# The two numerator products of a chunked mLSTM on 64x64 tiles of TensorE, with the causal block left out and two operations moved

### Which function is being tuned?

```python
x_c = silu(conv(x_t));  x_skip = x_c @ W_skip.T + b_skip
q = x_c @ W_q.T + b_q;  k = (x_c @ W_k.T + b_k) / 8;  v = x_t @ W_v.T + b_v
i_pre, f_pre = soft_cap(x_c @ W_i.T + b_i), soft_cap(x_c @ W_f.T + b_f)
def step(carry, inp):                    # over the 512 tokens
    m_t = max(ft + m, it); ie = exp(it - m_t); fe = exp(ft - m_t + m)
    c = fe * c + ie * outer(vt, kt);  n = fe * n + ie * kt
    return (c, n, m_t), (c @ qt) / max(sum(n * qt), 1.0)
h = sigmoid(x_t @ W_o.T + b_o) * hs
out = (layernorm_per_head(h) + x_skip) * silu(r_t)
result = x + (out @ W_down.T + b_down + xn) + channel_mix(xn)
```

### Which lines change?

The state product (from_state) and the weighted values (numerators) are cut into products of 64 contraction rows by 64 queries. The state product, whose two heads of a pair lie on partitions 0 to 63 and 64 to 127, becomes four products for each pair of heads. The weighted values become three products for each head (keys 0 on queries 0, keys 0 on queries 1, keys 1 on queries 1); the block of later keys on earlier queries, which is all zero after the mask, is not multiplied. The order of these products swaps rows and banks between two passes, with waits on two new semaphores. The scores move ahead of the skip product and the k transposes directly behind it (and behind the transposes of x), and VectorE weighs the scores ahead of q_decayed and skip in both tiles.

```diff
--- before.py
+++ after.py
@@ -627,6 +627,8 @@
         sc_emptied = [sem(f"sc_emptied{j}") for j in range(2)]
         masked = sem("masked")
         num_filled = sem("num_filled")
+        rows_swapped = sem("rows_swapped")
+        state_applied = sem("state_applied")
         num_emptied = sem("num_emptied")
         state_reset = sem("state_reset")
         cols_ready = sem("cols_ready")
@@ -829,6 +831,8 @@
                     mm = pe.matmul(bank, lhs[1], w[0][:, k, :], start=False, stop=k == nk - 1)
                 mm.then_inc(filled, 1)
 
+            block_of = [slice(0, T // 2), slice(T // 2, T)]
+
             def scores(b, h, c):
 
                 t = slice(c * T, (c + 1) * T)
@@ -859,21 +863,43 @@
                     pe.wait_ge(state_reset, b + 1)
                 pe.wait_ge(num_emptied, t + 1)
                 pe.wait_ge(q_dec_ready, t + 1)
+                settle(pe, pe_settled)
                 for j in range(PAIRS):
-                    for i in range(2):
-                        p = slice(HD * i, HD * (i + 1))
-                        pe.matmul(num_ps[:, i, j * HW:(j + 1) * HW], q_dec[p, j, :], state[p, j, :],
-                                  start=j == 0, stop=False, skip_group_check=True)
+                    for i, t2 in ((0, 0), (1, 1), (0, 1), (1, 0)):
+                        p, q = block_of[i], block_of[t2]
+                        mm = pe.matmul(num_ps[q, i, j * HW:(j + 1) * HW], q_dec[p, j, q], state[p, j, :],
+                                       start=j == 0, stop=False, skip_group_check=True)
+                mm.then_inc(state_applied, 1)
+
+            def weighted_values(c, i, j, keys, queries):
+
+                hd = 2 * j + i
+                p, q = block_of[keys], block_of[queries]
+                return pe.matmul(num_ps[q, i, j * HW:(j + 1) * HW], dec[c][p, i, j, q],
+                                 v_sb[p, hd * HW:(hd + 1) * HW], start=False, stop=True, skip_group_check=True)
 
             def numerators(kind, b, h, c):
 
                 emptied(kind, b, ("v", h, c))
                 for i in range(2):
                     pe.wait_ge(sc_emptied[i], sc_free(b, h, c, 1, i))
-                    for j in range(PAIRS):
-                        hd = 2 * j + i
-                        mm = pe.matmul(num_ps[:, i, j * HW:(j + 1) * HW], dec[c][:, i, j, :],
-                                       v_sb[:, hd * HW:(hd + 1) * HW], start=False, stop=True, skip_group_check=True)
+                settle(pe, pe_settled)
+                for j in range(PAIRS):
+                    weighted_values(c, 0, j, 0, 0)
+                    weighted_values(c, 0, j, 0, 1)
+                    mm = weighted_values(c, 1, j, 1, 1)
+                mm.then_inc(rows_swapped, 1)
+                pe.wait_ge(state_applied, tile_of(b, h, c) + 1)
+                settle(pe, pe_settled)
+                for j in range(2):
+                    weighted_values(c, 1, j, 0, 0)
+                pe.wait_ge(rows_swapped, tile_of(b, h, c) + 1)
+                settle(pe, pe_settled)
+                for j in range(PAIRS):
+                    if j + 2 < PAIRS:
+                        weighted_values(c, 1, j + 2, 0, 0)
+                    weighted_values(c, 1, j, 0, 1)
+                    mm = weighted_values(c, 0, j, 1, 1)
                 mm.then_inc(num_filled, 1)
 
             def state_update(kind, b, h, c):
@@ -959,12 +985,12 @@
                             tokens(kind, b, h, c, "o", xa_t[h], wo, KD)
                         tokens(kind, b, h, c, "r", xa_t[h], wr, KD)
                         tokens(kind, b, h, c, "v", xa_t[h], wv, KD)
+                        scores(b, h, c)
                         tokens(kind, b, h, c, "skip", xc, ws, KP)
                         if c == 1 and front:
                             transposes_x(kind, b, h + 1, n + 1)
-                        scores(b, h, c)
+                        k_tokens(kind, b, h, c)
                         from_state(b, h, c)
-                        k_tokens(kind, b, h, c)
                         numerators(kind, b, h, c)
                         if not (h == 1 and c == 1):
                             state_update(kind, b, h, c)
@@ -1558,17 +1584,14 @@
                         v_copy(kind, b, h, c)
                         if c == 1 and front:
                             x_normalise(kind, n + 1)
+                        weigh_scores(b, h, c)
                         q_decayed(kind, b, h, c)
                         skip(kind, b, h, c)
+                        silu_r(b, h, c)
+                        k_weighted(kind, b, h, c)
                         if c == 0:
-                            weigh_scores(b, h, 0)
-                            silu_r(b, h, 0)
-                            k_weighted(kind, b, h, 0)
                             gate_skip(b, h, 0)
                         else:
-                            silu_r(b, h, 1)
-                            weigh_scores(b, h, 1)
-                            k_weighted(kind, b, h, 1)
                             if front:
                                 x_low(kind, b, h + 1, n + 1, h2)
                                 mix(kind, b, h + 1, n + 1, h2)
```

### Where does the old version spend its time?

How to read it: one execution, slowest core, us unless ns; L and a number is a source line. 1 busy time by engine, 2 the same in 40 slices (tenths; PEclk the granted TensorE clock), 3 DMA queues, 4 the chain that set the end, 5 groups by cost and what they waited for, 6 DMA issues and landing times.

```text
span 1628.1 us, 37005 instructions
## 1 busy us (share of the span) xinstructions
PE 1598.7 (98%) x12792; PEld 1461.2 (90%) x12792; DVE 1222.9 (75%) x2833; ACT 761.3 (47%) x1793; POOL 1020.7 (63%) x1506
## 2 busy tenths in 40 slices
PE   7899999999999999999999999999999999999996
PEld 5789999999999999999999999999999999999995
DVE  4577777887777787777787777787777778777774
ACT  3444445444355445445445444544445544444541
POOL 6166656675656676666666665666565667565665
PEclk9999999999999999999999999999999999999997
DMA  7011111011111101112101111101111101111110
GB/s 239 24 38 50 45 52 52 23 39 49 45 52 52 37 25 52 49 45 52 50 13 51 49 45 52 52 20 42 49 45 52 52 30 32 49 46 51 53 35 19
DMA packets 112395, 77.60 MB, mean 48 GB/s; under 512 B 7904, under 2 KB 108640, under 8 KB 112368
## 3 DMA queue, kind: packets, MB, share of 16 engines
q1 hardware_dynamic: 109392, 76.99, 17.2%
q10 hardware_dynamic: 2976, 0.27, 0.1%
HBM read 68.33 MB, written 8.91 MB: 47 GB/s over the span
## 4 chain that ended last, share of the span: by engine, by line
PE 95%; POOL 1%; DVE 0%; issue 0%; ACT 0%; POOLq 0%; DVEq 0%; ACTq 0%
PE ring L749 15%; PE ring L750 14%; PE ring L751 14%; PE ring L827 9%; PE ring L828 9%; PE ring L829 9%; PE num_ps L875 7%; PE sc_ps L843 4%; PE num_ps L865 3%; PE ring L852 2%; PE sc_ps L885 2%; PE ring L896 2%; PE ring L743 2%; PE ring L798 1%; PE ring L796 1%; PE ring L818 0%
## 5 line engine op out<-in xcount | busy, mean ns | idle before, releaser
L1121 ACT ACTIVATE dec<-dec,cols_aw 128x128 f32<-128x128 f32 x512 | 156.7, 391 | 87.8 <-DMA dec<-row_scratch 85.5
L1200 POOL TENSOR_SCALAR_AFFINE_SELECT dec<-dec 128x1024 f32<-128x1024 f32 x64 | 70.8, 1106 | 172.6 <-ACT dec L1121 172.6
L1206 POOL TENSOR_TENSOR sr<-sr,mhg_all 128x512 f32<-128x512 f32 x64 | 86.2, 1346 | 135.2 <-DVE sk L1455 135.2
L749 PE MATMUL ring<-xc_hi,wk_hi 128*128 128x256 f32 x512 | 147.2, 288 | 0.0
L751 PE MATMUL ring<-xc_hi,wq_lo 128*128 128x256 f32 x512 | 144.7, 283 | 0.0
L749 PE MATMUL ring<-xc_hi,wq_hi 128*128 128x256 f32 x512 | 144.7, 283 | 0.0
L750 PE MATMUL ring<-xc_lo,wk_hi 128*128 128x256 f32 x512 | 144.7, 283 | 0.0
L750 PE MATMUL ring<-xc_lo,wq_hi 128*128 128x256 f32 x512 | 144.7, 283 | 0.0
L751 PE MATMUL ring<-xc_hi,wk_lo 128*128 128x256 f32 x512 | 144.5, 282 | 0.0
L1129 ACT ACTIVATE k_w<-sr 128x512 f32<-128x512 f32 x64 | 39.9, 623 | 209.6 <-DVE sr L1440 209.6
L1192 POOL TENSOR_TENSOR base<-base,xa 128x512 f32<-128x512 f32 x32 | 41.6, 1299 | 140.4 <-DVE xa L1420 140.4
(11 more groups left out here) (246 smaller groups left out, 5591.5 us busy)
## 6 DMA issues: line engine op xcount, KB each, us to landing
dec<-row_scratch SPq DMA_DIRECT2D x128, 256.0 KB, 4.2
g_all<-row_scratch SPq DMA_DIRECT2D x64, 256.0 KB, 4.0
xin<-in_L_attn_x_dram SPq DMA_DIRECT2D x32, 256.0 KB, 2.7
out_dram<-base SPq DMA_DIRECT2D x64, 128.0 KB, 2.0
stage<-in_L_attn_W_q_dram SPq DMA_DIRECT2D x1, 1024.0 KB, 7.3
stage<-in_L_attn_W_k_dram SPq DMA_DIRECT2D x1, 1024.0 KB, 9.9
stage<-in_L_attn_W_v_dram SPq DMA_DIRECT2D x1, 1024.0 KB, 6.6
stage<-in_L_attn_W_o_dram SPq DMA_DIRECT2D x1, 1024.0 KB, 8.9
```

The source lines that it names most:

```text
L749: pe.matmul(dst, w[0], act[0], start=first, stop=False, skip_group_check=True)
L1121: ins = nc.scalar.activation(dec[c][:, j, i, :], dec[c][:, j, i, :], ACT.Exp, scale=-1.0, bias=cols_aw[:, c, hd:hd + 1])
L1200: nc.gpsimd.affine_select(out=d, in_=d, compare_op=ALU.is_ge, fill=0.0, base=0, pattern=[[0, H], [1, T]], channel_multiplier=-1).then_inc( ...
L1206: nc.gpsimd.tensor_tensor(sr[c][:], sr[c][:], mhg_all[:], ALU.mult).then_inc(gain_ready, 1)
```

### How long did it take before?

| what | before |
|---|---|
| time, median of 3 | 1630.35 us |
| profiled execution, its own time | 1629.9 us |
| its span | 1628.1 us |
| TensorE busy (PE) | 1598.7 us, 98% |
| weight loads busy (PEld) | 1461.2 us, 90% |
| VectorE busy | 1222.9 us, 75% |
| GpSimd busy | 1020.7 us, 63% |
| ScalarE busy | 761.3 us, 47% |
| mean granted clock, share of full | 0.992 |

### Did it help?

About level: a run takes 0.29% more time than it did.

The changed kernel takes 1635.18 us (median of 19 runs, 1628.93 to 1642.91), the kernel before 1629.84 us (19 runs, 1628.45 to 1631.36): a ratio of 1.0029 with a 95% interval of 1.002 to 1.0039. The spread has grown as well, from 3 us to 14 us. The profiled execution took 1634.94 us.

What follows compares the result with a forecast made beforehand. TensorE, busy 98% of the span, was taken to bound the kernel. Per tile 0.44 us less and about 0.15 us back gave net 0.29 us x 64 = 18 us off 1630.35 us: 1612 us, range 1580 to 1652.

Steps and rivals of the forecast that it cites:

- The other engines have room: Engines beside TensorE: first mask ends at 813.5 us, q_dec (0.68 us on VectorE) hides behind the skip product; no new wait.
- The price of one small product: State product and weighted values on TensorE: one 64x64 record estimated at about 29 ns, half the columns of a 59 ns one.
- the sum: State product 0.93 us plus weighted values 1.39 us, together 2.32 us a tile instead of 2.76 us: 0.44 us less.
- The other case that I named: Loads of all tiles overlap on TensorE: three or four tiles share one 78 ns turn, gaining some 45 us.
- The cost of the borders: Run-out at the new wait for the weighted values' first half plus one more tile-shape change: about 0.15 us a tile back.
- The rival that small records can't be issued fast enough: TensorE issues no small record faster than 39 ns: 3.12 us replace 2.76 us, plus 0.2 us waits, 1666 us; slower 0.28.

### Why was the prediction wrong?

The forecast was 1612 us, a gain of 18 us; measured was 1635.18 us against 1629.84 us.

**The main cause.** The time that the cut products gave back on TensorE was lost to waits for VectorE (and to added changes of tile shape, below), and VectorE was late because it was held up by GpSimd. The changed order moves VectorE's operations under GpSimd's large ones, and some VectorE operations then last until the GpSimd operation ends: the 4-column product that starts mixed, the input of the channel mix, took 1202 ns on average instead of 406 ns, the low half of mixed 917 ns instead of 759 ns, the product for the gate silu(r_t) 922 ns instead of 745 ns. With GpSimd's large operations shrunk to 8 columns the changed kernel took 1590.81 us, 44 us less, while the same cut took only 7 us off the kernel before (1622.61 us). Without the large GpSimd operations the change is a gain of 31.8 us; with them it is a loss of 5 us. A part of the 44 us can be another hold-up: six times, for 9.6 us in all, VectorE waited for GpSimd's mask, and not once with the small operations.

The Trainium skill, "SBUF — State Buffer", section "Who interferes with whom", states that the port pair which VectorE and GpSimd share is an exclusive lock: a VectorE instruction with two SBUF inputs contends with a GpSimd instruction that reads SBUF, and one in a two-port mode, which a copy can enter, with GpSimd altogether. This case agrees: a 4-column product of two SBUF tiles that began at 880.02 us under a GpSimd addition ended 0.03 us behind it, and the product that weights the keys (k_w), with one input from PSUM and one from SBUF, took 691 to 693 ns all 64 times in both kernels.

**"The other engines have room", with no new wait on another engine, was the step that failed.** The prediction looked at two operations only, the mask and the decayed queries (q_dec), and saw that they are ready before TensorE asks for them. It did not follow VectorE's queue from the v product to the operation that TensorE waits for last, the low half of mixed, which the channel mix's key product (ffn_k) needs. In the kernel before, ffn_k began 55 ns behind the first of the two operations on the low half in 15 of 31 halves of the trace. In these halves VectorE's queue took 11.5 us from the copy of v to the end of the second (medians), with only 0.9 us idle. TensorE's few waits in the profile of before looked like room; they were a tie. In the changed kernel the queue took 11.6 us, with 0.5 us idle, so TensorE, though it had less to do, began ffn_k no earlier: 11.1 us after the start of the copy of v, where it had been 10.9 us. With the small GpSimd operations the queue took 10.7 us, and ffn_k began after 10.3 us. Over the run the product of the convolution ahead of ffn_k, with its waits, grew by 16.4 us, and the wait for k_w ahead of the state update, 10.5 us, is new.

**The price of one small product was over-estimated.** I reckoned 29 ns for a 64x64 record from 59 ns for a 64x128 one, as if the weight loads of the tiles queued behind each other. In the profile of the changed kernel with small GpSimd operations the state product takes 533 ns for 32 records (median of 64 tiles), 17 ns each, and the weighted values, which use three of the four 64x64 tiles, 1.46 us for 48 (mean), 30 ns each with their run-out. Over the run the two products shed 46.8 us (60.1 + 115.0 against 35.0 + 93.3 us) where the sum had 0.44 us x 64 = 28 us. The other case that I named, loads that overlap, three or four records to a turn of 78 ns, that is 20 to 26 ns a record and some 45 us gained, was the one nearer the truth. The Trainium skill, "TensorEngine Tiling (Array Packing)", section "Tiling Modes", states that different tiles can load weights and multiply in parallel; the 17 ns agree.

**The cost of the borders was under-estimated.** I allowed 0.15 us a tile for the run-out between the two passes and one more change of tile shape. With the order alone changed and the products left as before, the kernel took 1661.95 us, 32 us more, of which 30.2 us are longer stages of TensorE around the moved operations: 0.47 us a tile for two added borders. With the cut products there is one border less, since state product and weighted values have the same shape, and the other stages grew by 17.6 us over the run or 0.28 us a tile (v product 6.1, scores 6.2, skip 6.1, k transposes 2.3, transposes of xa -3.1 us). The same page of the Trainium skill, section "Key Properties" of the tiling modes, says that a change of tiling mode drains TensorE; the traces agree: between the v product and the scores the spacing of the records was 0.33 us, where it was 0.23 us without the border, and behind the border to the skip product 0.33 us instead of 0.22 us, so a border costs about 0.2 us.

The two sizes pull against each other: 46.8 - 17.6 = 29 us would have been TensorE's own gain, and 31.8 us was measured where nothing held VectorE up. So for TensorE alone the forecast gain of 18 us had the right direction and was too small, and the sum left out the engine that decided.

**Was the new order to blame?** Not alone. With the order moved and the products uncut the 4-column product of mixed already took 1186 ns, so the order makes the collisions, but with TensorE late behind its borders they cost only 4.2 us of waits. And without the new order the cut brings nothing either. With the cut products in the order of before the kernel took 1631.96 us: in each of the 64 tiles the weighted values then waited for the weighed scores, 18.7 us in all. The new order hides that wait, pays with borders, and shortens TensorE's way from the skip product to the state update and from the transposes of x to ffn_k, which is where VectorE and GpSimd meet.

**The rival that small records can't be issued fast enough** (39 ns each, 1666 us) is refuted by the 17 ns. That the longer program is the cost is refuted too: with GpSimd's operations small the change is worth 31.8 us with all 144 packets of instructions still loaded, and with the state product left uncut they fell to 16 and the kernel took 1639.19 us, no less.

What stays open: in the last half of the profiled run the state product waited 3.1 us for q_dec, because VectorE now weighs the scores first and the mask for them came late behind ScalarE's exponentials. Those had waited 1.5 us for a DMA and then 3.0 us for nothing that the profile shows. How much of the spread of 14 us (19 runs) comes from such events wasn't measured; with the small GpSimd operations it was 1.3 us (four runs). Whether the cut products in the order of before would gain with small GpSimd operations wasn't run; their wait for the weighed scores would stay.

### What carries over to other kernels?

A busy share of 98% doesn't mean that the whole of a saving on that engine is kept. For each stage behind the saving, take the operation it waits for, measure by how much that one was early, and follow its engine's queue back to where it last had a gap. On VectorE, also look for operations that begin under a large GpSimd one and end with it: their lengths depend on the order, so a 4-column operation can cost more than a microsecond after a move that adds no work. Count the borders between tile shapes before moving a small product between large ones: here each took about 0.2 us, 64 times.

### What did the runs show of the hardware?

- Four 64x64 tiles of float32 products with 65 columns ran at 17 ns a record, three tiles at 30 ns, where two 64x128 tiles had run at 59 ns and the full array at 114 ns.
- A change of tile shape cost TensorE about 0.2 us: 0.1 us in the last record before it and 0.1 us in the first behind it.
- A copy of 4 columns on VectorE took from 160 ns to 1.02 us, and a product of 4 columns from 156 ns to 1.20 us, by what GpSimd was doing. A product of 512 columns with one input from PSUM took 691 to 693 ns each of 64 times, with GpSimd busy for 63% of the span.
- TensorE's program was loaded again all through the loop once the state product was cut as well: 144 packets and 2.36 MB, against 16 packets and 0.26 MB with it uncut. The Trainium skill, "Advanced Engine Details and Errata", section "ISA Cache", gives 128 KB for TensorE in lines of 16 KB; the packets of 2.36 MB / 144 = 16 KB agree. No cost of these loads could be shown: the k and q projections took the same time within 0.2 us with them and without.
